# Two-layer graph attention on eight cores: far sums, weights of two heads and one half of the last norm change engine

## The chip, the cores and the metric

The kernel runs on 8 cores of one Trainium2 chip. Each core takes 2 of 16 graphs and runs the same program on them; the cores don't talk to each other. The metric is the device time in microseconds of the slowest core. Before the change three runs took 498.51, 499.04 and 505.61 us, so the median is 499.04 us. One more execution, the profiled one, took 496.37 us; all rows below come from it.

## The reference, cut to what matters

Each of two layers is a graph attention with 8 heads of 64 columns, added to its input and normalized per node:

```python
x = _layernorm(x + _L0_gnn_ref(x, adj, W_proj, W_att, b_att))   # relu(att @ xh) per head
x = _layernorm(x + _L1_gnn_ref(x, adj, W, a1, a2))              # no relu
# a layer, per head: scores = leaky_relu(s[i] + d[j]), masked by adj > 0,
# att = softmax(scores, axis=-1), out = att @ h;   x: (16, 1024, 512), adj: (16, 1024, 1024)
```

The kernel uses that exp of a leaky ReLU is one of two products of a row factor and a column factor, and which one depends only on the sign of s[i] + d[j]. So a head is two sums over edges: a near sum over those of one sign and a far sum over those of the other, each with an extra column that gives the denominator. The output of a row is (near + row factor * far) / denominator.

## The kernel before, in words

A core goes through 4 units: graph 0 and graph 1 of layer 0, then graph 0 and graph 1 of layer 1. A unit has 8 heads, so there are 32 heads, numbered `G` from 0 to 31; head 31 is the last head of the last unit. A graph's 1024 nodes are 8 tiles (`T`) of 128 rows, and a head has 8 steps (`it`), one for each tile of output rows. `HEADS` is 32, `H` is 8, `K` is 64 and `KD` is 65 (64 columns and the denominator's).

For one step TensorE adds 32 matmuls of 128x65 into one of four accumulator banks `acc` (`attend`, L1080): 16 for the near part and 16 for the far part. A bank holds 3 tiles, or 2; in head 31 always 2 (`acc_groups`, L282). When the tiles of a bank are done, VectorE multiplies their far sums by the row factors `pvq` into `far` (`read_far`, L866), and adds the near sums into `total` (`read_near`, L878), which gives the bank back. `far` has two buffers. At the start of the next head VectorE makes `den` and its reciprocal `inv` for all 8 tiles (`weights`, L888), and later multiplies `total` by `inv` into `o` (`combine`, L902) and adds `o` to the 64 columns of the head in `xs` (`add_residual`, L914).

The order of work is written out by hand on every engine: each engine's program is a loop over units, heads and steps with lists of slots (a slot is 8 * head in unit + step). `FILL` (L315) lists the slots in which `fill_tile` (L930) adds the mean of h for rows without an edge, one of 8 tiles in each. `RESIDUAL_AT` is the step of `combine` and `add_residual`, `LAST_RESIDUAL_AT` that of head 31. Scheduling is by semaphores; an engine does its instructions strictly in this order.

Other work of a head: ScalarE makes the signs of the head's scores (L541, 8 instructions of 1024 columns) and the high parts of its operand (L549), VectorE masks the signs into two edge matrices (L851, L858) and makes a low part (`low_part_q`, L864), GpSimd scales the operand and makes the other low part (L470, L478). TensorE can't start a head before its low parts are there (L1086, L1087). In the last unit there is no next unit to prepare.

The end of the kernel: in head 31 VectorE finishes the rows in four pairs of tiles (`finish_pair`, L951, in steps 4 to 7): weights, combine, residual, then the statistics of the norm over 512 columns (L965, L968). GpSimd turns them into `rstd` and `shift` (`rstd_pair`, L481: four small instructions), ScalarE applies them to the two tiles one after the other (`apply_tile`, L627), and SyncE waits for both and stores the pair, 512 KB, with one DMA (`store_out`, L373).

Of the kernel before, what the change touches and what calls it, by code (L numbers as in the profile page):

```python
# [74 lines left out]
def gat_two_layers(nc, x, xT_in, adjT, W0, W0T, A0, b0, W1, W1T, A1, ident_in, select_in, out):  # L75
    ctx = ExitStack()
    with ctx:
# [61 lines left out]
        den = sb("den", [P, T, 1], fp32)  # L139
        inv = sb("inv", [P, T, 1], fp32)  # L140
        o = sb("o", [P, T, K], fp32)
        stats = sb("stats", [P, T, 6], fp32)
# [132 lines left out]
        x_sums_spread = sem("x_sums_spread")  # L275
        rstds = sem("rstds")

        def wait(eng, s, value):
# [7 lines left out]
        def acc_group(G, it):  # L286

            g = next(g for g, (a, b) in enumerate(acc_groups(G)) if a <= it < b)
            return (3 * G + g, *acc_groups(G)[g])

        def graph(u):
# [22 lines left out]
        MEAN = 11  # L314
        FILL = [36, 37, 38, 39, 41, 43, 57, 58]  # L315
        SCORE_W, SQUARE_W = 52, 57
# [26 lines left out]
        def _(sp):  # L343
# [20 lines left out]
            def load_row(G):  # L364
# [6 lines left out]
                  .then_inc(rows_in[G % ROW_BUFS], 16)  # L371

            def store_out(u, k):  # L373

                sp.wait_ge(applied, T * u + PAIR * (k + 1))
                tiles = slice(k * PAIR, (k + 1) * PAIR)
                sp.dma_start(out[graph(u)].rearrange("(t p) d -> p t d", p=P)[:, tiles, :],
                             xs[graph(u)][:, tiles, :]).then_inc(out_stored, 16)

# [28 lines left out]
            for u in range(1, UNITS):  # L408
                store_s(u)
                for h in range(H):  # L410
# [9 lines left out]
                    load_row(H * u + h)  # L420
            for k in range(PAIRS):
                store_out(UNITS - 1, k)

            sp.wait_ge(out_stored, 16 * (UNITS - B) * PAIRS)

# [96 lines left out]
        def _(act):  # L522
# [104 lines left out]
            def apply_tile(u, t):  # L627

                if t % PAIR == 0:
# [3 lines left out]
                  .then_inc(applied, 1)  # L633

            act.dma_start(att_blocks[0][:, :, :], A0).then_inc(att_loaded[0], 16)
            act.dma_start(score_b[:, 0, :], b0.rearrange("(a h) -> a h", a=1).to_broadcast([P, H]))\
# [27 lines left out]
            for u in range(UNITS):  # L664
                prep, ends = u + 1 < UNITS, u > 0
                for h in range(H):
                    G = H * u + h
                    for it in range(T):
# [23 lines left out]
                        if u == 0 and s == SCORE_W + 1:  # L692
                            copy_score_weights(1)
                        if u == 0 and s == SQUARE_W:
                            square_columns(1)
            for t in range(T):
                apply_tile(UNITS - 1, t)

        @block.vector
        def _(dve):  # L700
# [165 lines left out]
            def read_far(G, it):  # L866

                n, a, b = acc_group(G, it)
                if it != b - 1:
                    return  # L870
                u, h = divmod(G, H)
                dve.wait_ge(attended, T * G + b)
                wait(dve, acc_read, n - 1)
                factor = pvq[graph(u)][:, 0, a:b, h:h + 1].to_broadcast([P, b - a, KD])
                parts = acc[n % ACCS][:, 0:(b - a) * W2].rearrange("p (t k c) -> p t k c", k=2, c=KD)
                nc.vector.tensor_tensor(far[n % 2][:, 0:b - a, :], parts[:, :, 1, :], factor, ALU.mult).then_inc(far_read, 1)  # L876

            def read_near(G, it):  # L878

                n, a, b = acc_group(G, it)  # L880
                if it != b - 1:
                    return
                dve.wait_ge(far_read, n + 1)
                parts = acc[n % ACCS][:, 0:(b - a) * W2].rearrange("p (t k c) -> p t k c", k=2, c=KD)
# [3 lines left out]
            def weights(G, tiles, step):  # L888
# [7 lines left out]
                dve.wait_ge(dens, step + 1)  # L896
                nc.vector.reciprocal(inv[:, tiles, :], den[:, tiles, :]).then_inc(dens, 1)
                if h == 0:
# [3 lines left out]
            def combine(G, tiles, step):  # L902

                ct = tiles.stop - tiles.start
                weight_of = inv[:, tiles, :].to_broadcast([P, ct, K])
                dve.wait_ge(dens, step + 2)
# [7 lines left out]
            def add_residual(G):  # L914
                u, h = divmod(G, H)
                x_h, o_h = xs[graph(u)][:, :, h * K:(h + 1) * K], o[:, :, :]
                dve.wait_ge(combined, G + 1)
                wait(dve, filled, fills_before(G))
# [3 lines left out]

            RESIDUAL_AT, LAST_RESIDUAL_AT = 6, 3

# [25 lines left out]

            def finish_pair(k, step):  # L951

                G, u = HEADS - 1, UNITS - 1
                tiles = slice(k * PAIR, (k + 1) * PAIR)
                weights(G, tiles, step)
                combine(G, tiles, step)
                x_h = xs[graph(u)][:, tiles, (H - 1) * K:D]
                dve.wait_ge(combined, G + k + 1)
                if k == 0:
# [6 lines left out]
                for t in range(tiles.start, tiles.stop):  # L966
                    dve.wait_ge(normed, 2 * (T * u + tiles.start) + 1 + t - tiles.start)
                    nc.vector.bn_aggr(mv[:, t, :], stats[:, t, :]).then_inc(normed, 1)  # L968

            nc.vector.memset(ones[:, :], 1.0)  # L970
# [39 lines left out]
            for u in range(UNITS):  # L1010
                prep, ends = u + 1 < UNITS, u > 0
                for h in range(H):
# [3 lines left out]
                    for it in range(T):  # L1016
# [19 lines left out]
                        if G > 0 and it == (LAST_RESIDUAL_AT if last else RESIDUAL_AT):  # L1036
                            combine(G - 1, slice(0, T), 2 * (G - 1))
                            add_residual(G - 1)
# [18 lines left out]
                        if prep and end_step(u, FACTORS, s):  # L1057
                            scale_factors(u + 1)
                        if last and it >= T - PAIRS:
                            k = it - (T - PAIRS)  # L1060
                            finish_pair(k, 2 * (HEADS - 1) + 2 * k)

# [252 lines left out]
```

## Time and profile before

| what | value |
|---|---|
| median of three runs | 499.04 us |
| profiled execution, its device time | 496.37 us |
| its span, first to last instruction, on the slowest core (core 3) | 494.6 us |
| spans of all cores | 488.4 to 494.6 us |
| busy of the span: PE, DVE, ACT, POOL | 88%, 81%, 75%, 36% |

PE is TensorE's matmuls, PEld its weight loads, DVE VectorE, ACT ScalarE, POOL GpSimd, SP SyncE. The shares are averages over the whole span; the change touches the last 25 us, and there the shares are others: TensorE ends 15 us before the span does. What lies between the span and the device time of this execution, 1.8 us, is start and end of the program outside the records.

### The profile page before, as it was taken

How to read it: one execution, taken by the hardware profiler on the slowest of the kernel's cores; microseconds unless marked ns; L12 is line 12 of the kernel's file. 1: busy time of each engine (PE TensorE's matmuls, PEld its weight loads, DVE VectorE, ACT ScalarE, POOL GpSimd, SP SyncE). 2: the span in 40 equal slices, each digit the busy share in tenths (PEclk: the TensorE clock that was granted, in tenths of full speed). 3: DMA queues.
4: the chain of work that ended last, by engine and by line, in shares of the span. 5: the costliest groups of instructions: out<-in, count | busy, mean ns of one | idle time of the engine just before them, and what ended most of it. 6: DMA issues, size and time to landing. Idle time of an engine off the chain costs nothing.

```text
span 494.6 us, 20255 instructions; the slowest of 8 cores (488.4 to 494.6 us)
## 1 busy us (share of the span) xinstructions
PE 435.7 (88%) x8956; PEld 406.6 (82%) x8956; DVE 402.5 (81%) x829; ACT 372.1 (75%) x500; POOL 180.0 (36%) x285
## 2 busy tenths in 40 slices
PE   3996789999979989799989999999989999876770
PEld 3885678999979988799978999999989999876770
DVE  0368667868897898887997998787998997989984
ACT  3238486777667997999975988999859969999404
POOL 0007213322244354345421635544324425564213
PEclk9999799999999899999999999999999999989795
DMA  8944995220128011110003111110022212220004
GB/s 223 313 158 117 307 308 172 88 86 32 59 70 236 31 62 45 42 41 10 3 8 131 46 45 45 46 46 3 3 61 84 79 30 105 88 89 3 1 3 170
DMA packets 16023, 43.14 MB, mean 87 GB/s; under 512 B 1856, under 2 KB 4544, under 8 KB 15680
## 3 DMA queue, kind: packets, MB, share of 16 engines
q1 hardware_dynamic: 15504, 41.78, 26.5%
q8 instruction: 70, 1.15, 0.9%
q14 instruction: 17, 0.14, 0.1%
q10 hardware_dynamic: 432, 0.07, 0.1%
HBM read 37.39 MB, written 4.46 MB: 85 GB/s over the span
## 4 chain that ended last, share of the span: by engine, by line
PE 47%; DVE 28%; issue 10%; ACT 6%; DMA 5%; POOL 2%; DVEq 0%; ACTq 0%; POOLq 0%
PE acc L1095 26%; PE wide L1131 9%; DVE neg L851 5%; PE misc L1118 4%; DVE xs L938 4%; ACT neg L541 3%; DMA rows<-s_home 2%; DVE total L885 2%; DVE far L876 2%; DMA att_blocks<-in_A 2%; PE acc L1131 1%; DVE x_sum L721 1%; PE wide L1188 1%; DVE pos L858 1%; PE acc L1141 1%
## 5 line engine op out<-in xcount | busy, mean ns | idle before, releaser
L541 ACT ACTIVATE neg<-rows,sd 128x1024 fp8e4<-128x1024 f32 x168 | 182.3, 1141 | 14.2 <-DMA rows<-s_home 14.2
L1095 PE MATMUL acc<-y_parts,pos 128*128 128x65 f16 x2816 | 123.5, 196 | 20.3 <-DVE y_parts L864 14.2
L1095 PEld LDWEIGHTS acc<-y_parts,pos 128*128 128x128 fp8e4 x2816 | 109.3, 100 | 27.3 <-issue 11.2
L1095 PE MATMUL acc<-y_parts,neg 128*128 128x65 f16 x2816 | 122.3, 196 | 0.0
L470 POOL TENSOR_TENSOR y<-h_ones,pvq 128x260 f32<-128x260 f32 x128 | 95.2, 768 | 74.1 <-DVE y_parts L864 58.4
L1095 PEld LDWEIGHTS acc<-y_parts,neg 128*128 128x128 fp8e4 x2816 | 105.3, 99 | 0.0
L478 POOL TENSOR_TENSOR y_parts<-y,y_parts 128x260 f16<-128x260 f32 x64 | 47.1, 756 | 132.4 <-ACT y_parts L549 132.3
L1095 PEld LDWEIGHTS acc<-y_parts,adj_rows 128*128 128x128 fp8e4 x1792 | 60.5, 98 | 3.3 <-DVE total L885 1.6
L1095 PE MATMUL acc<-y_parts,adj_rows 128*128 128x65 f16 x1792 | 61.5, 194 | 1.5 <-DVE y_parts L864 1.5
L541 ACT ACTIVATE adj_rows<-rows,sd 128x1024 fp8e4<-128x1024 f32 x56 | 60.9, 1141 | 0.0
L632 ACT ACTIVATE xs<-xs,shift,rstd 128x512 f32<-128x512 f32 x32 | 24.3, 807 | 30.6 <-POOL shift L491 30.6
L1131 PE MATMUL wide<-weight,xT 128*128 128x272 f32 x160 | 42.7, 411 | 3.2 <-issue 2.8
L851 DVE SCALAR_TENSOR_TENSOR neg<-neg,mask 128x512 int32<-128x512 int32 x46 | 36.1, 785 | 10.2 <-ACT neg L541 10.2
L876 DVE TENSOR_TENSOR far<-acc,pvq 128x195 f32<-128x195 f32 (+1 forms) x97 | 31.8, 327 | 14.2 <-PE acc L1095 14.0
L851 DVE SCALAR_TENSOR_TENSOR neg<-neg,s_ps 128x512 int32<-128x512 int32 x42 | 28.6, 681 | 15.7 <-ACT neg L541 15.4
L549 ACT ACTIVATE y_parts<-y 128x520 f16<-128x520 f32 x64 | 40.9, 640 | 0.0
L1131 PEld LDWEIGHTS wide<-weight,xT 128*128 128x128 f32 x160 | 29.8, 197 | 8.7 <-issue 3.5
L858 DVE TENSOR_TENSOR pos<-neg,mask 128x512 int32<-128x512 int32 x46 | 34.5, 751 | 0.7
L1118 PE MATMUL wide<-weight,xT 128*128 128x256 f32 x128 | 31.6, 389 | 1.3 <-ACT h_ones L576 1.3
L885 DVE TENSOR_TENSOR total<-acc,far 128x195 f32<-128x195 f32 (+1 forms) x97 | 31.7, 327 | 0.2
L858 DVE TENSOR_TENSOR pos<-neg,s_ps 128x512 int32<-128x512 int32 x42 | 28.4, 675 | 0.0
L541 ACT ACTIVATE xT<-rows,sd 128x1024 fp8e4<-128x1024 f32 x24 | 26.1, 1143 | 1.5 <-PE misc L1118 1.5
(139 smaller groups left out, 622.1 us busy)
## 6 DMA issues: line engine op xcount, KB each, us to landing
rows<-s_home SPq DMA_DIRECT2D x31, 512.0 KB, 4.6
adj_rows<-in_adjT SPq DMA_DIRECT2D x16, 512.0 KB, 9.4
xs<-in_x SPq DMA_DIRECT2D x8, 512.0 KB, 11.0
out_x<-xs SPq DMA_DIRECT2D x8, 512.0 KB, 2.8
weight<-in_W SPq DMA_DIRECT2D x4, 512.0 KB, 16.0
xT<-in_xT SPq DMA_DIRECT2D x4, 512.0 KB, 10.9
xs<-in_xT SPq DMA_DIRECT2D x4, 512.0 KB, 11.1
neg<-in_W0T SPq DMA_DIRECT2D x1, 1024.0 KB, 7.4
```

The costliest lines, as they stand in the source:

```text
L470: product = nc.gpsimd.tensor_tensor(y[:, k, tiles], h_ones[q][:, tiles, h, :], factor, ALU.mult)
L478: low = nc.gpsimd.tensor_tensor(yp[:, 0, tiles, 1, :], y[:, 0, tiles], yp[:, 0, tiles, 0, :], ALU.subtract)
L541: nc.scalar.activation(edge_bufs(G)[0][:, t, :], s_ps[:, :] if G == 0 else rows[G % ROW_BUFS][:, :], ACT.Sign, bias=sd[graph(u)][:, t, H + ...
L549: nc.scalar.activation(y_parts[G % 2][:, k, :, 0, :], y[:, k], ACT.Copy).then_inc(rounded, 1)
L632: nc.scalar.activation(x_t, x_t, ACT.Identity, bias=shift[:, t:t + 1], scale=rstd[:, t:t + 1])\
L851: nc.vector.scalar_tensor_tensor(n32, n32, SIGN_TO_EDGE, m32, ALU.logical_shift_right, ALU.bitwise_and).then_inc(neg_made, 1)
L858: nc.vector.tensor_tensor(p32, n32, m32, ALU.bitwise_xor).then_inc(edges, 1)
L876: nc.vector.tensor_tensor(far[n % 2][:, 0:b - a, :], parts[:, :, 1, :], factor, ALU.mult).then_inc(far_read, 1)
L885: nc.vector.tensor_tensor(total[G % 2][:, a:b, :], parts[:, :, 0, :], far[n % 2][:, 0:b - a, :], ALU.add)\
L1095: last = nc.tensor.matmul(acc[bank % ACCS][:, at:at + KD], edge[:, t, cols], y_parts[G % 2][:, k, t, part], start=(t == 0 and part == 0), ...
L1118: last = nc.tensor.matmul(high_bank(u, t)[:, 0:HALF], xT_rooms[u][:, t, k, :], weight[layer(u)][:, k, HIGH], start=(k == 0), stop=(k == F ...
L1131: last = nc.tensor.matmul(low_bank(u, t)[:, cols], xT_rooms[u][:, t, k, :], weight[layer(u)][:, k, cols], start=(k == 0), stop=(k == F - 1))
```

## The change

Six edits, all but one confined to heads 29 to 31:

1. From step 3 of head 30 on, the far sums are multiplied by ScalarE (`scale_far`), one instruction per tile, 13 in all, in place of 6 of VectorE's `read_far`. `read_near` stays on VectorE and waits for them.
2. The multiplication of `total` by `inv` of heads 29 and 30 is done by ScalarE (`weight_tiles`), one instruction per tile, 8 for a head: for head 29 in step 3 of head 30, for head 30 in step 1 of head 31, ahead of the far sums of that step. Head 30's result goes to a part of `y`, which is free by then, and head 31's reciprocals to `inv_last`.
3. `add_residual` of head 30 comes in step 2 of head 31 in place of step 3.
4. The last two fills of every unit come one slot earlier (56 and 57 in place of 57 and 58).
5. The last head's `weights` of a pair are made right behind its `read_near`, in steps 1, 3, 5 and 7, and the rest of the pair is finished one step later, the last pair behind the loop.
6. Of the last pair VectorE applies the norm to tile 7 (`apply_last`) and ScalarE to tile 6; SyncE stores tile 7 first and then tile 6, each with a DMA of 256 KB.

```diff
         inv = sb("inv", [P, T, 1], fp32)
+        inv_last = sb("inv_last", [P, T, 1], fp32)
         o = sb("o", [P, T, K], fp32)
...
         rstds = sem("rstds")
+        applied_v = sem("applied_v")
+        far_act = sem("far_act")
+        combined_act = sem("combined_act")
...
             return (3 * G + g, *acc_groups(G)[g])
+        ACT_FAR = T * (HEADS - 2) + 3
+        ACT_O = HEADS - 3
+        def inv_of(G):
+            return inv_last if G == HEADS - 1 else inv
+        def o_of(G):
+            return y[:, 0, :, 0:K] if G == HEADS - 2 else o[:, :, :]
...
         MEAN = 11
-        FILL = [36, 37, 38, 39, 41, 43, 57, 58]
+        FILL = [36, 37, 38, 39, 41, 43, 56, 57]
         SCORE_W, SQUARE_W = 52, 57
...
-            def store_out(u, k):
-                sp.wait_ge(applied, T * u + PAIR * (k + 1))
-                tiles = slice(k * PAIR, (k + 1) * PAIR)
+            def store_tiles(u, tiles):
                 sp.dma_start(out[graph(u)].rearrange("(t p) d -> p t d", p=P)[:, tiles, :],
                              xs[graph(u)][:, tiles, :]).then_inc(out_stored, 16)
+            def store_out(u, k):
+                sp.wait_ge(applied, T * u + PAIR * (k + 1))
+                store_tiles(u, slice(k * PAIR, (k + 1) * PAIR))
+            def store_last():
+                sp.wait_ge(applied_v, 1)
+                store_tiles(UNITS - 1, slice(T - 1, T))
+                sp.wait_ge(applied, T * UNITS - 1)
+                store_tiles(UNITS - 1, slice(T - 2, T - 1))
...
                     load_row(H * u + h)
-            for k in range(PAIRS):
+            for k in range(PAIRS - 1):
                 store_out(UNITS - 1, k)
-            sp.wait_ge(out_stored, 16 * (UNITS - B) * PAIRS)
+            store_last()
+            sp.wait_ge(out_stored, 16 * ((UNITS - B) * PAIRS + 1))
...
                   .then_inc(applied, 1)
+            def scale_far(G, it):
+                n, a, b = acc_group(G, it)
+                if it != b - 1 or T * G + it < ACT_FAR:
+                    return
+                u, h = divmod(G, H)
+                act.wait_ge(attended, T * G + b)
+                act.wait_ge(acc_read, n - 1)
+                for t in range(a, b):
+                    at = (t - a) * W2 + KD
+                    last = nc.scalar.activation(far[n % 2][:, t - a, :], acc[n % ACCS][:, at:at + KD], ACT.Copy,
+                                                scale=pvq[graph(u)][:, 0, t, h:h + 1])
+                last.then_inc(far_act, 1)
+            def weight_tiles(G, tiles, step):
+                act.wait_ge(dens, step + 2)
+                if G == HEADS - 2:
+                    act.wait_ge(lo_v, HEADS)
+                    act.wait_ge(lo_q, HEADS)
+                else:
+                    act.wait_ge(residual, min(G, HEADS - 2))
+                for t in range(tiles.start, tiles.stop):
+                    last = nc.scalar.activation(o_of(G)[:, t, :], total[G % 2][:, t, 0:K], ACT.Copy, scale=inv[:, t, :])
+                last.then_inc(combined_act, 1)
...
                             copy_score_weights(1)
+                        if G > ACT_O and it == (1 if G == HEADS - 1 else 3):
+                            weight_tiles(G - 1, slice(0, T), 2 * (G - 1))
+                        scale_far(G, it)
                         if u == 0 and s == SQUARE_W:
                             square_columns(1)
-            for t in range(T):
+            for t in range(T - PAIR):
                 apply_tile(UNITS - 1, t)
+            apply_tile(UNITS - 1, T - PAIR)
...
                 n, a, b = acc_group(G, it)
-                if it != b - 1:
+                if it != b - 1 or T * G + it >= ACT_FAR:
                     return
...
                     return
-                dve.wait_ge(far_read, n + 1)
+                if T * G + it < ACT_FAR:
+                    dve.wait_ge(far_read, n + 1)
+                else:
+                    dve.wait_ge(far_act, n - acc_group(*divmod(ACT_FAR, T))[0] + 1)
                 parts = acc[n % ACCS][:, 0:(b - a) * W2].rearrange("p (t k c) -> p t k c", k=2, c=KD)
...
                 dve.wait_ge(dens, step + 1)
-                nc.vector.reciprocal(inv[:, tiles, :], den[:, tiles, :]).then_inc(dens, 1)
+                nc.vector.reciprocal(inv_of(G)[:, tiles, :], den[:, tiles, :]).then_inc(dens, 1)
                 if h == 0:
...
                 ct = tiles.stop - tiles.start
-                weight_of = inv[:, tiles, :].to_broadcast([P, ct, K])
+                weight_of = inv_of(G)[:, tiles, :].to_broadcast([P, ct, K])
                 dve.wait_ge(dens, step + 2)
...
                 u, h = divmod(G, H)
-                x_h, o_h = xs[graph(u)][:, :, h * K:(h + 1) * K], o[:, :, :]
-                dve.wait_ge(combined, G + 1)
+                x_h, o_h = xs[graph(u)][:, :, h * K:(h + 1) * K], o_of(G)
+                if G < ACT_O:
+                    dve.wait_ge(combined, G + 1)
+                else:
+                    dve.wait_ge(combined_act, G - ACT_O + 1)
                 wait(dve, filled, fills_before(G))
...
                 nc.vector.tensor_tensor(x_h, o_h, x_h, ALU.add).then_inc(residual, 1)
-            RESIDUAL_AT, LAST_RESIDUAL_AT = 6, 3
+            RESIDUAL_AT, LAST_RESIDUAL_AT = 6, 2
...
-            def finish_pair(k, step):
+            def weights_of_pair(k):
+                weights(HEADS - 1, slice(k * PAIR, (k + 1) * PAIR), 2 * (HEADS - 1) + 2 * k)
+            def finish_pair(k):
                 G, u = HEADS - 1, UNITS - 1
                 tiles = slice(k * PAIR, (k + 1) * PAIR)
-                weights(G, tiles, step)
-                combine(G, tiles, step)
                 x_h = xs[graph(u)][:, tiles, (H - 1) * K:D]
-                dve.wait_ge(combined, G + k + 1)
+                combine(G, tiles, 2 * (HEADS - 1) + 2 * k)
+                dve.wait_ge(combined, ACT_O + k + 1)
                 if k == 0:
...
                     nc.vector.bn_aggr(mv[:, t, :], stats[:, t, :]).then_inc(normed, 1)
+            def apply_last():
+                dve.wait_ge(rstds, 4 * PAIRS * UNITS)
+                x_t = xs[graph(UNITS - 1)][:, T - 1, :]
+                nc.vector.tensor_scalar(x_t, x_t, rstd[:, T - 1:T], shift[:, T - 1:T], ALU.mult, ALU.add).then_inc(applied_v, 1)
...
                         if G > 0 and it == (LAST_RESIDUAL_AT if last else RESIDUAL_AT):
-                            combine(G - 1, slice(0, T), 2 * (G - 1))
+                            if G <= ACT_O:
+                                combine(G - 1, slice(0, T), 2 * (G - 1))
                             add_residual(G - 1)
...
                             scale_factors(u + 1)
-                        if last and it >= T - PAIRS:
-                            k = it - (T - PAIRS)
-                            finish_pair(k, 2 * (HEADS - 1) + 2 * k)
+                        if last and it % PAIR:
+                            weights_of_pair(it // PAIR)
+                        if last and it and it % PAIR == 0:
+                            finish_pair(it // PAIR - 1)
+            finish_pair(PAIRS - 1)
+            apply_last()
         @block.tensor
         def _(pe):
```

## Rows read from the trace of the kernel before

**Rows 1.** The page: span and busy time of each engine.
```profile
span 494.6 us, 20255 instructions; the slowest of 8 cores (488.4 to 494.6 us)
PE 435.7 (88%) x8956; PEld 406.6 (82%) x8956; DVE 402.5 (81%) x829; ACT 372.1 (75%) x500; POOL 180.0 (36%) x285
```

**Rows 2.** A stretch: length; busy (count) PE, PEld, DVE, ACT, POOL; clock, DMA share, GB/s.
```profile
479.10:488.30 9.20, 0.04 (x2) 0.00 (x0) 8.65 (x31) 4.52 (x6) 4.33 (x12) 0.71 0.31 115
```

**Rows 3.** Timeline of DVE, heads 30 and 31: start, duration, line, tiles, idle before.
```profile
468.56 0.69 DVE L864 TENSOR_TENSOR y_parts<-y,y_parts 128x520 f16<-128x520 f32 x1
...
471.80 0.23 DVE L894 TENSOR_SCALAR den<-total,inv_bound 128x8 f32<-128x8 f32 x1
...
473.00 0.29 DVE L876 TENSOR_TENSOR far<-acc,pvq 128x130 f32<-128x130 f32 x1 [0.73 <-PE acc L1095]
...
473.54 1.40 DVE L938 SCALAR_TENSOR_TENSOR xs<-h_mean,empty,xs 128x512 f32<-128x512 f32 x2
...
475.60 0.68 DVE L911 TENSOR_TENSOR o<-total,inv 128x512 f32<-128x512 f32 x1
476.31 0.69 DVE L921 TENSOR_TENSOR xs<-o,xs 128x512 f32<-128x512 f32 x1
476.92 0.23 DVE L894 TENSOR_SCALAR den<-total,inv_bound 128x2 f32<-128x2 f32 x1
...
477.38 0.29 DVE L911 TENSOR_TENSOR o<-total,inv 128x128 f32<-128x128 f32 x1
...
479.45 0.27 DVE L876 TENSOR_TENSOR far<-acc,pvq 128x130 f32<-128x130 f32 x1
...
485.01 0.27 DVE L876 TENSOR_TENSOR far<-acc,pvq 128x130 f32<-128x130 f32 x1
485.32 0.29 DVE L885 TENSOR_TENSOR total<-acc,far 128x130 f32<-128x130 f32 x1
485.65 0.23 DVE L894 TENSOR_SCALAR den<-total,inv_bound 128x2 f32<-128x2 f32 x1
...
487.96 0.30 DVE L968 BATCH_NORM_AGGREGATE mv<-stats 128x2 f32<-128x6 f32 x2
```

**Rows 4.** Timeline of PE: near blocks of steps 0 and 2 of head 31.
```profile
470.74 0.68 PE L1095 MATMUL acc<-y_parts,pos 128*128 128x65 f16 x16
...
472.80 0.68 PE L1095 MATMUL acc<-y_parts,pos 128*128 128x65 f16 x16
```

**Rows 5.** End of the chain of waits: start, duration, what.
```profile
489.85 0.81 ACT xs L632
490.66 0.70 ACTq L77
```

**Rows 6.** SyncE's line of the stores: durations in ns, starts; time to landing.
```profile
L377 SPq DMA_DIRECT2D out_x<-xs x8: 372/372/388, 409.6 to 491.4; - x8
...
DMA to landing us min/median/max: 2.8/2.8/3.4
```

**Rows 7.** Groups of ACT by shape: count, busy us, mean ns, idle before.
```profile
L632 ACT ACTIVATE xs<-xs,shift,rstd 128x512 f32<-128x512 f32 x32 | 24.3, 807 | 30.6 <-POOL shift L491 30.6
...
L617 ACT ACTIVATE x_spread<-x_sum 128x512 f32<-128x512 f32 x4 | 2.5, 616 | 0.0
...
L588 ACT ACTIVATE weight<-acc 128x64 f32<-128x64 f32 x1 | 0.2, 224 | 4.3 <-PE acc L1141 4.3
```

**Rows 8.** Timeline of ACT: two small copies, one right behind the other.
```profile
330.79 0.19 ACT L567 ACTIVATE sd<-wide 128x16 f32<-128x16 f32 x1 [0.48 <-PE wide L1131]
330.87 0.38 ACT L568 ACTIVATE h_ones<-wide 128x256 f32<-128x256 f32 x1
```

**Rows 9.** Groups of DVE by shape: operations with one tensor as input.
```profile
L732 DVE TENSOR_SCALAR mask<-adj_rows 128x1024 fp8e4<-128x1024 int32 x16 | 11.8, 743 | 11.4 <-DMA adj_rows<-in_adjT 11.4
...
L811 DVE TENSOR_SCALAR pvq<-pvq,scale 128x128 f32<-128x128 f32 x4 | 1.1, 281 | 3.2 <-POOL scale L442 3.2
```

**Rows 10.** DMA, 490 to 494.6 us, in 40 equal slices.
```profile
GB/s 392 392 374 410 338 125 18 0 0 0 0 0 0 0 0 0 0 0 0 107 356 356 374 410 356 410 392 374 427 374 338 232 54 0 0 0 0 0 0 0
```

More of the change, by code:

```diff
@@ L371, in load_row @@
                   .then_inc(rows_in[G % ROW_BUFS], 16)
+            def store_tiles(u, tiles):
+                sp.dma_start(out[graph(u)].rearrange("(t p) d -> p t d", p=P)[:, tiles, :],
+                             xs[graph(u)][:, tiles, :]).then_inc(out_stored, 16)
             def store_out(u, k):
                 sp.wait_ge(applied, T * u + PAIR * (k + 1))
-                tiles = slice(k * PAIR, (k + 1) * PAIR)
-                sp.dma_start(out[graph(u)].rearrange("(t p) d -> p t d", p=P)[:, tiles, :],
-                             xs[graph(u)][:, tiles, :]).then_inc(out_stored, 16)
+                store_tiles(u, slice(k * PAIR, (k + 1) * PAIR))
[4 more added lines that the diff above has]
+                store_tiles(UNITS - 1, slice(T - 2, T - 1))
             sp.dma_start(W_turned[0], W0T).then_inc(turned_loaded[0], 16)
```

## The prediction

> **What bounds the kernel now.** I read the page's busy times first, then the timeline of the last heads, then the chain of waits at the end. The page names TensorE, 88% of 494.6 us [rows 1], but the change lies where TensorE is nearly done. It must be judged by what ends last there. By the stretch of 479.1 to 488.3 us TensorE is finished and VectorE is busy for 8.65 of 9.20 us [rows 2].
>
> VectorE's timeline shows why. It is behind until 471.80, then waits 0.73 us for TensorE's first pair of head 31, and from 473.00 on it has no gap up to 488.26, the end of the last statistics [rows 3]. In 473.00 to 488.26 lie four far and near products, two fills, the weighting and the residual of head 30 and four finished pairs. TensorE takes 2.06 us for a pair of tiles [rows 4] and so delivers the last one at 470.74 + 8 x 1.03 = 478.98, nine microseconds before VectorE is through. Then come, one behind the other, GpSimd's four instructions (until 489.85), ScalarE's two tiles (0.81 + 0.70 us, to 491.37) [rows 5] and the last store, issued at 491.40 and landed 2.8 us later [rows 6]; 0.4 us after that the span ends.
>
> Head 30's start isn't touched: what TensorE needs of VectorE for head 31, the low part, is done at 469.25 [rows 3], before head 31 begins at 470.74 [rows 4], and no edit comes ahead of it on VectorE. So TensorE's end stays at 478.98 and only the path behind it counts. The eight cores' spans are 488.4 to 494.6 us [rows 1] with one program, so the slowest core's gain stands for all.
>
> **ScalarE's price for a small product.** No row shows a copy of 64 columns with a scale that is read from memory. The nearest: 64 columns from PSUM without it take 224 ns; 512 columns from SBUF take 616 ns without, 807 ns with two such operands, so one adds 0.095 us [rows 7]. 256 columns take 0.38 us [rows 8], which makes 0.81 ns a column, so 64 columns from SBUF are 0.616 - 448 x 0.00081 = 0.25 us. Neighbours overlap by 0.10 us (0.81 and then 0.70) [rows 5]. I take 0.22 us from start to start for a far sum (PSUM) and 0.25 for a weighting (SBUF), plus 0.10 at the end of a series. The lower bound is 0.08 us, the step between the two small copies [rows 8]; the upper is 0.70, that of a tile of 512 columns [rows 5].
>
> **Edits 1 to 5, as one path.**
> (a) Head 30, banks of steps 3 to 7: the far products leave VectorE, but near still waits for TensorE and then for ScalarE. For the last bank TensorE is done at 470.74, a reader wakes 0.20 later (as 473.00 after 472.80 [rows 3, 4]), two products take 0.54, near starts at 471.54, and 0.33 later come the weights (near to den, 485.32 to 485.65 [rows 3]): 471.87 against 471.80, a loss of 0.07. Head 29's weighting runs while ScalarE has nothing else and is needed only there; I cost it at nothing. If ScalarE weren't idle, its 2.1 us would show before head 29's residual. The three products of the bank before end about 0.4 us after VectorE has become free; this is taken up by the wait for TensorE that follows.
> (b) The weights take 0.46 (476.92 to 477.38 [rows 3]), so ScalarE starts head 30's weighting at 472.39. Eight by 0.25 and 0.10: 474.49. Only behind it, in ScalarE's order, come the far products of head 31's first pair: 474.39 + 0.54 = 474.93. Near starts at 474.99; before, it started at 473.33. VectorE meanwhile does the first fill, which is moved ahead of this wait and so costs nothing (0.66 off the path), and then idles for 2 us.
> (c) From there: near 0.21 (its 0.29 less 0.08, as VectorE's neighbours overlap when neither needs the other: the residual lasts 0.69 and the next starts after 0.61), second fill 0.66 (two take 1.40), weights 0.38 (0.46 less that same 0.08), residual 0.61 [rows 3], and the first pair's combine starts at 476.85; before, at 477.38. The residual finds its product ready since 474.49.
> (d) The rest of a pair takes 2.07 (477.38 to 479.45), then near, den and inv 0.33 + 0.46: 2.86 a pair with the far product gone, whose 0.31 (485.01 to 485.32) was on the path [rows 3]. Near of pair 1 starts at 478.92, of pair 3 at 484.64; its combine at 485.43, its statistics end 2.15 later (2.07 and the overlap): 487.58. ScalarE has these products ready early, as TensorE ends at 478.98, so they wait for VectorE.
>
> VectorE gains 0.68 us. Counted by what is removed it is the same: four far products 1.24, one weighting 0.71 (475.60 to 476.31), one fill 0.66, less the start at 474.99 in place of 473.00, 1.99: 0.62.
>
> The moved fills of the three other units change places with two products and one edge chunk; the low part, for which TensorE waits, comes behind both as before. I cost them at nothing. Their cover is TensorE's backlog of edges for the next head; without it each unit would lose 0.7.
>
> **Edit 6.** GpSimd takes 1.59 from the statistics to ScalarE's start (488.26 to 489.85 [rows 5]): 489.17. ScalarE applies tile 6 until 489.98. VectorE's apply isn't in the trace. Single-input operations take 743 ns for 1024 columns and 281 for 128 [rows 9], 0.51 ns a column, so 0.48 for 512; the upper bound is the 0.69 of a two-input one [rows 3]. I take 0.50: 489.67. SyncE issues the first store at 489.70 and, as an issue holds it 0.37 us, the second at 490.07, when tile 6 is ready too. Before: 491.40.
>
> The landing of 2.8 us [rows 6] is 1.34 us of transfer (0.52 MB at about 390 GB/s [rows 10]) and 1.5 of fixed parts. Both halves share the engines, so the last byte comes as with one store issued at 489.70: 492.5, and the span ends 0.4 later, at 492.9.
>
> **Sum.** 494.6 - 492.9 = 1.7 us: 0.68 on VectorE, 0.70 for the tile that no longer waits for another and some 0.3 as VectorE's tile starts the transfer earlier. The profiled execution's 496.37 us would be 494.7. It lies 2.7 us under the median of the runs; the change takes off the same there: 499.04 - 1.7 = 497.3 us.
>
> **The rivals.**
> *A: small products cheap.* At 0.08 us each, (b) ends ScalarE's series with TensorE's pair, near starts at about 473.3, 1.7 earlier, and the gain is 3.4: 495.6 us. For it speaks the step of 0.08, against it that it stands behind 16 columns and without a scale. Chance 10%.
>
> *B: the weighting as the new wait; slower.* Twelve small products lie on the path: two in (a), ten in (b). Each 0.1 us more takes 1.2 from the gain; from 0.14 over my price (0.36 to 0.39 each) the change loses. At the upper bound of 0.70, some 0.46 more, it is 5.5 less: 499.04 + 3.8 = 502.8 us. Against it: the overlap in [rows 5]. One instruction of 0.68 us becomes eight of 0.25, in front of the product that VectorE waits for. Chance 8%, mostly between 499 and 501. In a sentence of its own: the Trainium skill (VectorE: DVE Perf Modes, the errata section) says that operations from SBUF pay a fixed time each, so that many small tiles pay it many times, and its ScalarE row gives 240 ns for 64 columns; ScalarE: Activation LUTs (Rules for kernel authors) wants multiplications on VectorE. By these figures, 0.09 for the scale added and no overlap, a weighting would be 0.33, and the estimated sum 0.6 us less gain; rows 7 agree that most of the 224 ns is fixed, rows 5 speak for the overlap.
>
> *C: two stores no faster than one.* If the second store has its own 2.8 to 3.4 us from 490.07, it lands at up to 493.5 and the span ends at 493.9: gain 0.7, 498.3 us. For it: a landing of 3.4 exists [rows 6]. Chance 10%.
>
> *D: the moved fills cost.* If in the three earlier units 0.7 us falls on the path each time, 2.1 go, and the change ends at 499.5 us, no gain. Nothing in the rows shows VectorE's fills there as the last thing waited for. Chance 7%.
>
> **Numbers.** My forecast has 65%, with 496.6 to 498.2 as its own range (a price between 0.18 and 0.30). The range of 495.0 to 500.4 takes in A, C, D, most of B and some scatter of the runs (498.51 to 499.04, and one of 505.61, which would need to be repeated to matter). 2% is 10 us, about what a measurement of this kernel can tell from no change; no case reaches it. Faster by over 2%: 0.01; within 2%: 0.97; slower by over 2%: 0.02, for what I haven't seen.
>
> **What would show it.** The changed kernel's trace should have near of head 31's first pair at 4 us behind head 31's start and idle time of some 2 us before it, released by ScalarE; a start-to-start of 0.22 to 0.25 us in the new products; 2.86 us from pair to pair; VectorE's statistics ending 8.6 us behind TensorE's end, not 9.3; 0.5 us for the applied tile on VectorE; two stores 0.37 us apart and the span's end 3.2 us behind the first. It is wrong if the idle time before near is over 3.6 us, if TensorE's last matmul moves, or if the second store lands more than 3 us after its issue.

## The result and the profile after

The changed kernel took 496.69 us in the median of 20 runs, the kernel before 498.85 us in 20 runs beside them. The ratio is 0.9957, with a 95% interval of 0.9946 to 0.9969: 2.1 us faster (1.5 to 2.7), where 1.7 had been forecast. A later series on another chip gave 0.9961 (0.9942 to 0.9981).

Some executions, whatever the kernel, and the profiled one of the changed kernel among them (503.61 us), have a lower granted clock on some cores (there cores 4 to 7, 0.936 against 0.962) and take some per cent longer, so ratios compare the others and the rows of after are those of core 1, whose span is 496.3 us. Spans can't be compared directly either: on cores with the higher clock head 31 begins anywhere between 463 and 475 us, whichever the kernel. What the change touches is compared from there. I call the time from TensorE's first block of head 31 to the end of the span **the rest**; it is 23.89 us before in the mean of the eight cores (23.82 to 23.98; for core 3, 494.6 - 470.74 [rows 4]) and 21.80 us after (21.75 to 21.86). That is 2.09 us, as much as the device time gained.

On TensorE of the changed kernel, core 1, the first block of head 31, and the first block of its second pair, at whose start the first pair is done (timeline: start, duration):

```profile
474.50 0.68 PE L1168 MATMUL acc<-y_parts,pos 128*128 128x65 f16 x16
...
476.56 0.68 PE L1168 MATMUL acc<-y_parts,pos 128*128 128x65 f16 x16
```

VectorE behind it, same core (idle time before an instruction and its releaser in brackets):

```profile
475.26 0.29 DVE L942 TENSOR_TENSOR total<-acc,far 128x130 f32<-128x130 f32 x1 [0.90 <-ACT far L669]
475.58 0.23 DVE L951 TENSOR_SCALAR den<-total,inv_bound 128x8 f32<-128x8 f32 x1
...
475.97 0.70 DVE L998 SCALAR_TENSOR_TENSOR xs<-h_mean,empty,xs 128x512 f32<-128x512 f32 x1
478.54 0.29 DVE L942 TENSOR_TENSOR total<-acc,far 128x130 f32<-128x130 f32 x1 [1.87 <-ACT far L669]
478.75 0.74 DVE L998 SCALAR_TENSOR_TENSOR xs<-h_mean,empty,xs 128x512 f32<-128x512 f32 x1
...
479.75 0.69 DVE L981 TENSOR_TENSOR xs<-y,xs 128x512 f32<-128x512 f32 x1
480.36 0.28 DVE L968 TENSOR_TENSOR o<-total,inv_last 128x128 f32<-128x128 f32 x1
...
482.42 0.26 DVE L942 TENSOR_TENSOR total<-acc,far 128x130 f32<-128x130 f32 x1
...
485.25 0.26 DVE L942 TENSOR_TENSOR total<-acc,far 128x130 f32<-128x130 f32 x1
...
490.70 0.30 DVE L1031 BATCH_NORM_AGGREGATE mv<-stats 128x2 f32<-128x6 f32 x2
492.58 0.55 DVE L1037 TENSOR_SCALAR xs<-xs,rstd,shift 128x512 f32<-128x512 f32 x1 [1.58 <-POOL shift L515]
```

Near of the first pair starts at 4.04 behind the start of head 31 (478.54 - 474.50), after a wait of 1.87 us for ScalarE; before, the far product, now gone, started at 2.26 [rows 3, 4]. From there a pair takes 2.83 us (482.42 to 485.25), and the statistics end at 491.00, 16.50 behind the start; before 17.52 (488.26 - 470.74).

ScalarE on the same core shows what was waited for:

```profile
476.09 2.02 ACT L682 ACTIVATE y<-total,inv 128x64 f32<-128x64 f32 x8 [0.86 <-DVE inv L954]
478.01 0.49 ACT L669 ACTIVATE far<-acc,pvq 128x65 f32<-128x65 f32 x2
478.82 0.52 ACT L669 ACTIVATE far<-acc,pvq 128x65 f32<-128x65 f32 x2 [0.32 <-PE acc L1168]
...
492.58 0.81 ACT L656 ACTIVATE xs<-xs,shift,rstd 128x512 f32<-128x512 f32 x1 [1.32 <-POOL shift L515]
```

TensorE's first pair is done at 476.56, but ScalarE is in the eight weightings until 478.1 and only then does the two far products. At the end both engines apply a tile from 492.58 on; the two stores of 256 KB land 2.1 and 2.3 us behind their issue. The issues of the same core (KB each, median us to landing):

```profile
out_x<-xs SPq DMA_DIRECT2D x1, 512.0 KB, 2.8
out_x<-xs SPq DMA_DIRECT2D x2, 256.0 KB, 2.2
```

The span ends 5.3 us behind the statistics; before it was 6.3 (494.6 - 488.26). So between these two cores VectorE's earlier end gives 1.02 us and the stretch behind the statistics, which I call **the tail**, 1.0; in the means over all cores it is 1.04 and 1.05, together the 2.09.

### The profile page after: what moved, and what is told of

The parts are those of the page before. It is cut to its first block, busy times and chain, and to the rows that moved or that the text cites. A ratio compares the mean times of both kernels' runs of the same rounds, so it can differ in the third digit from the quotient of the medians.

```text
span 501.6 us, 20279 instructions; the slowest of 8 cores (488.1 to 501.6 us)
## 1 busy us (share of the span) xinstructions
PE 447.1 (89%) x8956; PEld 413.5 (82%) x8956; DVE 399.6 (80%) x822; ACT 378.9 (76%) x528; POOL 180.3 (36%) x285
## 4 chain that ended last, share of the span: by engine, by line
PE 46%; DVE 28%; issue 10%; ACT 8%; DMA 5%; POOL 2%; DVEq 0%; POOLq 0%; ACTq 0%
PE acc L1168 22%; PE wide L1204 10%; PE misc L1191 5%; DVE neg L905 5%; ACT neg L565 4%; DVE xs L998 4%; DVE total L942 3%; DMA rows<-s_home 3%; DVE far L930 2%; PE acc L1204 2%; PE wide L1261 2%; DVE x_sum L775 1%; DVE pos L912 1%; PE acc L1214 1%; DMA att_blocks<-in_A 1%
## 5 line engine op out<-in xcount | busy, mean ns | idle before, releaser
L502 POOL TENSOR_TENSOR y_parts<-y,y_parts 128x260 f16<-128x260 f32 x64 | 48.2, 773 | 136.4 <-ACT y_parts L573 136.3
L1204 PE MATMUL wide<-weight,xT 128*128 128x272 f32 x160 | 44.4, 423 | 3.2 <-issue 2.8
L930 DVE TENSOR_TENSOR far<-acc,pvq 128x195 f32<-128x195 f32 (+1 forms) x91 | 30.0, 330 | 14.9 <-PE acc L1168 14.9
L656 ACT ACTIVATE xs<-xs,shift,rstd 128x512 f32<-128x512 f32 x31 | 23.5, 806 | 12.5 <-POOL shift L515 12.5
L591 ACT ACTIVATE sd<-wide 128x16 f32<-128x16 f32 x28 | 5.0, 177 | 32.0 <-PE wide L1204 31.8
```

The costliest lines, as they stand in the source:

```text
L502: low = nc.gpsimd.tensor_tensor(yp[:, 0, tiles, 1, :], y[:, 0, tiles], yp[:, 0, tiles, 0, :], ALU.subtract)
L656: nc.scalar.activation(x_t, x_t, ACT.Identity, bias=shift[:, t:t + 1], scale=rstd[:, t:t + 1])\
L1204: last = nc.tensor.matmul(low_bank(u, t)[:, cols], xT_rooms[u][:, t, k, :], weight[layer(u)][:, k, cols], start=(k == 0), stop=(k == F - 1))
```

## The experiments

"Near" stands for the start of the near sum of head 31's first pair, counted like the rest and the statistics' end from the start of head 31. All three are means over the eight cores of the run's profile; the cores of a run agree within 0.1 to 0.5 us, where a ratio of device times has an interval of 0.6 to 0.8 us to each side. Where no ratio is given, the verdict rests on the trace. The cuts of code are shortened, some of their comments are added here, and each is against the kernel that its expectation names.

### Edit 6 alone

```diff
-            for t in range(T):
-                apply_tile(UNITS - 1, t)
+            for t in range(T - PAIR):
+                apply_tile(UNITS - 1, t)
+            apply_tile(UNITS - 1, T - PAIR)
...
+            apply_last()          # VectorE, behind the last finish_pair
+            store_last()          # SyncE, in place of the last store_out
```

> The kernel before with edit 6 alone: the last pair's norm on two engines, two stores. Measured behind the start of head 31 (TensorE's first block of it) the span lasted 23.9 us before and 21.8 after. My theory, that edit 6 and the moves of edits 1 to 5 each bring about 1.0 and simply add: 22.8 us here, ratio 0.998. Rival C, that two stores are no faster than one: 23.5 to 23.9, ratio 0.999 to 1.000.

Measured: the rest is 22.9 us, the statistics end at 17.5 as before, and the span 5.3 behind them. Ratio 0.9983 (0.9967 to 0.9999). Edit 6 brings 1.0 us, and rival C, by which the rest would have been 23.5 or more, falls.

### The change without edit 6

```diff
-            for k in range(PAIRS - 1):
-                store_out(UNITS - 1, k)
-            store_last()
+            for k in range(PAIRS):
+                store_out(UNITS - 1, k)
...
-            apply_last()
```

> The changed kernel without edit 6: one store of 512 KB for the last pair and both tiles on ScalarE. My theory: VectorE's gain of 1.0 stays, 22.8 us behind the start of head 31, ratio 0.998. Rival: most of the gain is edit 6's, then 23.5 or more and a ratio of 0.9995 or more.

Measured: the rest is 22.85, the statistics end at 16.5 as in the change; ratio 0.9987 (0.9976 to 0.9998). Edits 1 to 5 bring 1.04 us. With the 0.99 of edit 6 that is 2.03, against 2.09 for the whole: the two halves add.

### Edit 4 alone

```diff
-        FILL = [36, 37, 38, 39, 41, 43, 57, 58]
+        FILL = [36, 37, 38, 39, 41, 43, 56, 57]
```

> The kernel before with edit 4 alone: the last two fills of each unit one slot earlier. My theory: the first of them falls into VectorE's wait for TensorE's first pair of head 31, so 0.6 to 0.7 us go from the end (23.2 behind the start of head 31) and nothing changes in the earlier units: ratio 0.9987. Rival D, that the moved fills cost 0.7 us in each earlier unit: head 31 starts about 2 us later and the ratio is 1.002 to 1.004.

Measured: no gain. The rest is 23.95, the statistics end at 17.5 to 17.7; ratio 1.0007 (0.9990 to 1.0024). VectorE on core 6 shows why:

```profile
469.53 0.70 DVE L938 SCALAR_TENSOR_TENSOR xs<-h_mean,empty,xs 128x512 f32<-128x512 f32 x1
470.35 0.29 DVE L876 TENSOR_TENSOR far<-acc,pvq 128x130 f32<-128x130 f32 x1
...
470.89 0.74 DVE L938 SCALAR_TENSOR_TENSOR xs<-h_mean,empty,xs 128x512 f32<-128x512 f32 x1
472.41 0.29 DVE L876 TENSOR_TENSOR far<-acc,pvq 128x130 f32<-128x130 f32 x1 [0.78 <-PE acc L1095]
```

The first fill does fall into the wait for the first pair. But the second pair's far product then waits 0.78 us for TensorE. In the kernel before, on core 3, it started 0.20 us behind TensorE's second pair (472.80 + 2.06 = 474.86 [rows 4]): it was TensorE's already, and the 0.66 us saved ahead of it were worth nothing.

```profile
475.06 0.29 DVE L876 TENSOR_TENSOR far<-acc,pvq 128x130 f32<-128x130 f32 x1
```

My expectation was wrong, and so was the sentence of the prediction that VectorE has no gap from 473.00 on: 473.54 + 1.40 is 474.94 [rows 3], and the 0.12 us to 475.06 are the trace of TensorE setting the start again. Rival D would have given a ratio of 1.002 to 1.004; the interval leaves its lower edge open.

### Head 30's weighting back on VectorE, in the wait

```diff
-                        if G > ACT_O and it == (1 if G == HEADS - 1 else 3):
+                        if G == ACT_O + 1 and it == 3:            # ScalarE
...
+                        if last and it == 0:                      # VectorE, behind the fill
+                            combine(G - 1, slice(0, T), 2 * (G - 1))
```

> The changed kernel with head 30's weighting back on VectorE, in the wait before head 31's first near sum (step 0), one instruction of 0.68 us; head 31's weighted rows go to y. My theory: ScalarE's eight weightings are what VectorE waits 1.87 us for. Without them the first pair's far products are ready 0.5 us after TensorE's pair, near starts 2.8 us behind the start of head 31 in place of 4.0, and 1.2 us go: 20.6 us behind the start of head 31, ratio 0.9933. Rival: the wait is for TensorE's pair and the far products themselves, then near stays at 3.5 or later and at most 0.5 us go.

Measured: near at 2.81, the rest 20.6; ratio 0.9949 (0.9935 to 0.9963). VectorE on core 3, where head 31 starts at 470.26:

```profile
471.73 0.70 DVE L998 SCALAR_TENSOR_TENSOR xs<-h_mean,empty,xs 128x512 f32<-128x512 f32 x1
472.34 0.69 DVE L968 TENSOR_TENSOR o<-total,inv 128x512 f32<-128x512 f32 x1
473.07 0.29 DVE L942 TENSOR_TENSOR total<-acc,far 128x130 f32<-128x130 f32 x1
```

One instruction of 0.69 us fits into the wait that it had caused on ScalarE, and near follows without a gap. Edit 2, as far as head 30 goes, costs 1.2 us against leaving that work on VectorE and moving it into the gap. The device time shows less of it: the trace has this kernel 3.3 us ahead of the kernel before, the ratio says 2.5 us (1.8 to 3.2). The rest says nothing about what comes ahead of head 31, so some of the difference may lie there (see rival D below); the record doesn't show what it is.

### Twice the weighting (rival B)

```diff
                 for t in range(tiles.start, tiles.stop):
+                    if G == HEADS - 2:
+                        nc.scalar.activation(y[:, 1, t, 0:K], total[G % 2][:, t, 0:K], ACT.Copy, scale=inv[:, t, :])
                     last = nc.scalar.activation(o_of(G)[:, t, :], total[G % 2][:, t, 0:K], ACT.Copy, scale=inv[:, t, :])
```

> The changed kernel in which ScalarE does each of head 30's eight weightings twice (the second result goes to a free part of y): 16 instructions ahead of the first pair's far products in place of 8. This is rival B put to the test. If the weightings are on the path, eight more at 0.24 us put near of the first pair 1.93 us later (6.0 in place of 4.04 behind the start of head 31) and the span's end 1.9 later, 23.7 behind the start: as slow as the kernel before, ratio 0.9995. If something else ends VectorE's wait, near stays at 4.0 and the rest at 21.8.

Measured: near at 5.96, the rest 23.7. Eight more instructions cost 1.91 us, all of it at the end. The row that shows the wait, on core 0 (head 31 starts at 470.02), and two of ScalarE's sixteen:

```profile
475.98 0.29 DVE L944 TENSOR_TENSOR total<-acc,far 128x130 f32<-128x130 f32 x1 [3.79 <-ACT far L669]
```

```profile
473.53 0.34 ACT L683 ACTIVATE y<-total,inv 128x64 f32<-128x64 f32 x1
473.77 0.34 ACT L684 ACTIVATE y<-total,inv 128x64 f32<-128x64 f32 x1
```

Rival B's mechanism is real, then: each small product ahead of the awaited ones costs its full step. What it lacked is the price. A small product lasts 0.34 us and the next starts 0.24 behind it.

### The far products first

```diff
+                        scale_far(G, it)
                         if G > ACT_O and it == (1 if G == HEADS - 1 else 3):
                             weight_tiles(G - 1, slice(0, T), 2 * (G - 1))
-                        scale_far(G, it)
```

> The changed kernel with ScalarE's order turned in step 1 of head 31: first the two far products, then head 30's eight weightings. My theory: near moves to 2.8 behind the start of head 31 (from 4.04), but ScalarE has then already waited for TensorE's pair and ends the weightings at 4.7, so the residual starts at 4.75 in place of 5.25: only 0.5 us go, 21.3 behind the start, ratio 0.9935 to 0.995. Rival, that only near's wait counts: 1.2 us go, 20.6.

Measured: near at 2.82, the rest 21.3. On core 2 the wait has moved, as expected, from near to the residual:

```profile
473.54 0.29 DVE L942 TENSOR_TENSOR total<-acc,far 128x130 f32<-128x130 f32 x1 [0.64 <-ACT far L669]
...
475.44 0.69 DVE L981 TENSOR_TENSOR xs<-y,xs 128x512 f32<-128x512 f32 x1 [0.61 <-ACT y L682]
```

### All far products back on VectorE

```diff
-        ACT_FAR = T * (HEADS - 2) + 3
+        ACT_FAR = T * HEADS
```

> The changed kernel with all far products back on VectorE (edit 1 undone; the weightings of heads 29 and 30 stay on ScalarE, and nothing waits behind them). My theory: VectorE does its own far product at 2.26 behind the start of head 31, near is at 2.6, 1.46 us earlier; the three later pairs pay 0.31 each again. So it is 0.55 faster than the change: 21.25 behind the start, ratio about 0.994. Rival, that edit 1 earns its place: slower than the change, 22.5 or more.

Measured: near at 2.6 to 2.9, a pair takes 3.18 us in place of 2.83, the rest is 21.5. That is 0.3 less than the change. With head 30's weighting ahead of them on ScalarE the far products there cost more than they bring: 0.35 us saved in each of three pairs, 1.4 lost at the first. Where nothing stands ahead of them, as in the run with 20.6, near would come only 0.14 earlier without them (2.67 against 2.81), so there they should earn some 0.9 us; this is an estimate from these numbers, no run shows it.

### A pipelined version

```diff
+            def weight_pair(k):          # ScalarE: head 31's weightings, two tiles
+                ...
-                        if last and it and it % PAIR == 0:
+                        if last and it > 1 and it % PAIR:
                             finish_pair(it // PAIR - 1)
```

> The changed kernel with head 30's weighting on VectorE in the wait (as in the run with that alone), head 31's weightings on ScalarE, two small instructions a pair, and each pair finished behind the near sum and weights of the next, so that ScalarE's work lies beside the statistics. My theory: the weighting's 0.33 leaves VectorE and so do some waits of one instruction for the one before; a pair takes 2.46 us in place of 2.83, near of pair 1 comes at TensorE's pace, 4.9 behind the start, and the statistics end at 14.1 in place of 15.3: 19.4 us behind the start of head 31, ratio 0.991. Rival, that ScalarE's two small instructions and the two crossings come late and VectorE waits: 20.5 or more.

Measured: the statistics end at 13.85 (0.25 better than expected), near of the second pair comes at TensorE's pace (2.06 behind the first), then pairs of 2.45 and 2.37 us. But the rest is 19.95: the tail grew from 5.3 to 6.1 us. DMA traffic of core 2, 481 to 490.3 us in 40 slices, and the issues of that stretch:

```profile
GB/s 0 0 0 35 0 0 0 0 0 0 0 0 238 396 405 388 361 370 282 388 388 396 379 335 370 361 379 396 405 361 370 396 414 344 396 396 106 0 0 0
...
out_x<-xs SPq DMA_DIRECT2D x3, 512.0 KB, 2.9
out_x<-xs SPq DMA_DIRECT2D x2, 256.0 KB, 2.9
```

The queue has no gap from the first store to the last. Pair 2's 512 KB are issued 0.7 us ahead of the last pair, whose two 256 KB stores now take 2.9 us to land and not 2.2 (2.8 to 3.2 and 3.0 to 3.3 us over the cores).

### The pipelined version with earlier and smaller stores

```diff
+            for t in range(PAIR):
+                apply_tile(UNITS - 1, t)
             weight_pair(PAIRS - 1)
...
+            for t in range(T - 2 * PAIR, T - PAIR):
+                sp.wait_ge(applied, T * (UNITS - 1) + t + 1)
+                store_tiles(UNITS - 1, slice(t, t + 1))
```

> The pipelined kernel with two edits at the end: ScalarE applies the first pair's norm ahead of the last pair's weighting, and the third pair is stored as two DMAs of 256 KB, each behind its tile. In the pipelined run the statistics ended at 13.85 behind the start of head 31, but the span 6.0 to 6.2 later in place of 5.3. My theory: the last stores wait there for the 1.34 us transfer of the pair before, issued 0.7 us ahead of them. With half of it gone earlier the end comes 5.3 to 5.4 behind the statistics, 19.2 behind the start: 0.7 less than the pipelined run, ratio to before 0.990. Rival, that ScalarE or SyncE is late itself: 19.9 stays.

Measured: the rest is 19.2, the tail 5.3 to 5.4, as expected. The engines are not what changed: in this run and in the one before it the last two tiles are applied from 15.43 us on, and their stores are issued at 16.0 and 16.4, counted from the start of head 31. Only the landing of the last store comes at 18.8 in place of 19.5. So it is the stores issued earlier, and not ScalarE or SyncE being late. Both edits of this run change those: pair 1's 512 KB are issued 0.9 us earlier, and pair 2's go as two halves. What each brings isn't shown. On core 2 the small stores land quickly again:

```profile
out_x<-xs SPq DMA_DIRECT2D x2, 512.0 KB, 2.9
out_x<-xs SPq DMA_DIRECT2D x4, 256.0 KB, 2.2
```

This version beats both kernels by the trace: 4.7 us less than before and 2.6 less than the change. Its fastest run is 492.18 us, against 494.91 of the change and 496.08 of the kernel before on the same chip; that points the same way, but there is no ratio with an interval.

### The same, fills of the earlier units as before (rival D)

```diff
+        OLD_FILL = FILL[:6] + [57, 58]
+        def fill_slots(u):
+            return FILL if u == UNITS - 1 else OLD_FILL
```

> The same, with the slots of the fills of the three earlier units as they were before the change (57 and 58), the last unit's as changed. Rival D, that the moved fills cost something in the earlier units: from the first low part to that of head 31 VectorE took 419.5 us with the old slots and 420.0 with the new ones in the mean over cores, with a scatter of 0.6. If that is real, 0.5 us less here than in the run before this one; if it is scatter, the two agree within it. What lies behind the start of head 31 is the same in both, 19.2.

Measured: the rest is 19.2 again. The fills' effect on the earlier units stays open. Over the stretch from head 14's low part to head 25's, which lies beside no other edit, this kernel took 145.9 us and the one of the run before 146.3, each with a standard error of 0.4 to 0.5 over cores. All profiled executions together give 145.8 with the old slots (3 executions, 24 cores) and 146.2 with the new ones (11, 88 cores), a difference of 0.4 with an error of 0.3. The stretch holds the moved fills of two of the three earlier units, so rival D's 0.7 us each would be 1.4 there, which the difference excludes; a cost of up to 1 us it doesn't, nor does it show one. Device times don't settle it: the fastest runs were 491.33 us here and 492.18 with the new slots, one run each. Of the five ratios of kernels with the new slots, one (the change, 20 runs) gives what the rest says, and the other four give 0.2 to 0.8 us less gain; the one ratio with the old slots, that of edit 6 alone, gives 0.15 us less. Only the 0.8 goes beyond the ratio's own interval.

### One store for the last pair

```diff
                 sp.wait_ge(applied_v, 1)
-                store_tiles(UNITS - 1, slice(T - 1, T))
                 sp.wait_ge(applied, T * UNITS - 1)
-                store_tiles(UNITS - 1, slice(T - 2, T - 1))
+                store_tiles(UNITS - 1, slice(T - 2, T))
```

> The changed kernel with the last pair stored by one DMA of 512 KB, issued when both engines have applied their tiles. My theory: the two stores share the engines, so the last byte comes with the first issue plus 2.8; splitting brings only the 0.26 us by which VectorE's tile is ready earlier. So 22.05 behind the start of head 31, in place of 21.8. Rival C, that two stores are no faster than one: 21.8 or less here.

Measured: the rest is 22.2. Two stores in place of one bring 0.4 us, splitting the norm the other 0.6 of edit 6. The single store was issued 0.31 us later than the first of the two, so 0.26 was expected and 0.38 came. Rival C, that two are no faster than one, falls here too.

### The changed kernel again

> The changed kernel once more, on the chip of the three runs before it: 21.8 us behind the start of head 31 and a ratio of 0.996 to the kernel before.

Measured: the rest is 21.8, ratio 0.9961 (0.9942 to 0.9981).

## Why the prediction was right, and where its steps missed

**The price of a small product.** Taken as 0.25 us (SBUF) and 0.22 (PSUM), 2.10 us for eight. Measured: eight in 2.02 and 0.24 from start to start, two far products in 0.52. As the groups of core 1 show (460 us on), a weighting lasts 335 ns and a far product 311:

```profile
L669 ACT ACTIVATE far<-acc,pvq 128x65 f32<-128x65 f32 x13 | 3.3, 311 | 6.0 <-PE acc L1168 6.0
L682 ACT ACTIVATE o<-total,inv 128x64 f32<-128x64 f32 x8 | 2.0, 335 | 2.9 <-DVE inv L954 2.9
```

The Trainium skill (ScalarE: Activation LUTs, What ACT_TABLE_LOAD costs) gives 186 ns and 0.833 ns a column, 93 ns for each per-partition pointer operand and an overlap of 93 ns between neighbours. As an estimate from that page, an instruction of 64 columns with one such operand takes 332 ns, and 239 from start to start; the trace agrees with 335 ns and 0.24 us.

**Steps (a) to (d).** Each start, counted from the start of head 31, as forecast and as measured on core 1: weights of head 30 at 1.13 and 1.08; near at 4.25 and 4.04; the first combine at 6.11 and 5.86; near of the next pair at 8.18 and 7.92; 2.86 and 2.83 us a pair; the statistics' end at 16.84 and 16.50. The order and the waits are the ones forecast; the forecast's sizes add up to 0.34 us too late, 0.21 of it up to near, that is in the weights, ScalarE's series and the hand-overs around them. The idle time before near, put at 2 us, was 1.87.

**The term that missed.** VectorE's gain was put at 0.68 and measured at 1.02 to 1.04; that is why 1.7 became 2.1. The forecast of 497.3 us lies 0.6 above the measured 496.69: 0.4 from this term, and 0.2 because 20 runs put the kernel before at 498.85 and not at 499.04. And one reading was wrong: "from 473.00 on it has no gap". The start of the second pair's far product was TensorE's. It did no harm to the sum, which was worked forward from near of the first pair, where in the changed kernel VectorE is late enough. But the cross-check that counted one fill as 0.66 us "removed" fails for that edit alone, as its run showed, so its agreement with the sum (0.62 and 0.68) was partly luck. Edit 4's fill is worth something only because edit 2 has made a wait to hide it in.

**Edit 6.** GpSimd's part 1.58 us (1.59 taken), VectorE's tile 0.55 (0.50 taken), the span's end 5.30 behind the statistics (5.32 forecast). The two stores were 0.39 us apart (0.37 taken) and the span ended 3.15 us behind the first (3.2 forecast). All but the tile's price are from rows of the same instructions. That both halves end like one store issued with the first of them holds to 0.1 us: the run with one store, issued 0.31 us later, ended 0.38 later.

**Rivals.** A (0.08 us each) and C fell by measurement. B is the right mechanism at the wrong price: the weighting is the new wait, 1.87 us of it, and it eats 1.2 of what the change would bring without it; doubling it leaves 0.2 us of the gain. The Trainium skill (ScalarE: Activation LUTs, Rules for kernel authors) wants multiplications on VectorE. The runs for head 30 agree: VectorE did in 0.69 us of its idle time what ScalarE did in 2.02 us while VectorE waited. In the pipelined version the multiplications of head 31 are on ScalarE nevertheless, 0.58 us for a pair beside VectorE's 1.29 us of statistics, and the rest fell from 20.6 to 19.95; that run changed the order too, so the share of the moved multiplications isn't shown. D is open below 1 us.

## What to carry to other kernels

When work is moved to another engine, ask what stands behind it in that engine's order: here eight products, needed only 1.6 us behind their end, delayed two others that VectorE was waiting for, by 1.2 us. Before counting a removed instruction as gained, look at the next instruction that another engine can set the start of; a gap of 0.1 us ahead of it is enough to cancel what is saved before it. And when a tail gets shorter, its stores come closer together: check that the last one still finds the queue empty.

## What the runs showed of the hardware

A store of 256 KB landed 2.2 us behind its issue and one of 512 KB 2.8, so as an estimate 0.6 us for each 256 KB and about 1.6 fixed; issued 0.7 us behind a store of 512 KB, in the pipelined version, the smaller one took 2.9. VectorE's multiply-add of 512 columns with two operands per partition took 0.55 us, ScalarE's 0.81. ScalarE's instructions of 64 columns kept their overlap in a series: 0.34 us each, 0.24 apart, sixteen in a row.
